# Sums of the stage between scan and attention one piece ahead, with three buffers

## The diff under test

VectorE makes the first join ahead of the loop, and in each turn of the loop joins piece st + 1 before it goes on with piece st. `a`, `q` and `xn` get three buffers, and the waits that guard them look three pieces back.

```diff
-        NR = 4
+        NR, AR, XR = 4, 3, 3
...
-        xn = s.sb("xn", [128, 2, WC])
+        xn = s.sb("xn", [128, XR, WC])
...
-        a = [s.sb(f"a{i}", [128, WC]) for i in range(2)]
-        q = [s.sb(f"q{i}", [128, 2, TT]) for i in range(2)]
+        a = [s.sb(f"a{i}", [128, WC]) for i in range(AR)]
+        q = [s.sb(f"q{i}", [128, 2, TT]) for i in range(AR)]
...
-                if st >= 2:
-                    sp.wait_ge(z_done, st - 1)
+                if st >= XR:
+                    sp.wait_ge(z_done, st - XR + 1)
...
-                if st >= 2:
-                    pool.wait_ge(c_full, st - 1)
-                    pool.wait_ge(z_full, st - 1)
+                if st >= AR:
+                    pool.wait_ge(c_full, st - AR + 1)
+                    pool.wait_ge(z_full, st - AR + 1)
...
-                if st >= 2:
-                    pool.wait_ge(z_done, st - 1)
+                if st >= AR:
+                    pool.wait_ge(z_done, st - AR + 1)
...
+            join(0)
             for st in range(S):
                 j = (st - HALF) // 2
-                join(st)
+                if st + 1 < S:
+                    join(st + 1)
                 if st < HALF:
                     put_z(st)
```

More of the change, by code:

```diff
@@ L958, in mid_phase @@
         nat_here = [s.sem(f"nat_here{i}") for i in range(NR)]
-        tur_here, xn_here, x1_out = ([s.sem(f"{n}{i}") for i in range(2)] for n in ("tur_here", "xn_here", "x1_out"))
+        tur_here, x1_out = ([s.sem(f"{n}{i}") for i in range(2)] for n in ("tur_here", "x1_out"))
+        xn_here = [s.sem(f"xn_here{i}") for i in range(XR)]
         n_done, b_done, a1_done, a_done, c_full, z_full, sq_done, var_full, ln_done, rs_done, t_done, xb_done, z_done = (
@@ L1006, in load_xn @@
                 u, c = divmod(st, NCH)
-                if st >= 2:
-                    sp.wait_ge(z_done, st - 1)
-                sp.dma_start(xn[rows(st), st % 2, :], xnd[u][:, c * WC:c * WC + WC]).then_inc(xn_here[st % 2], 16)
+                if st >= XR:
+                    sp.wait_ge(z_done, st - XR + 1)
+                sp.dma_start(xn[rows(st), st % XR, :], xnd[u][:, c * WC:c * WC + WC]).then_inc(xn_here[st % XR], 16)
             for u in range(U):
@@ L1021, in _ @@
                 pool.wait_ge(nat_here[st % NR], 48 * (st // NR) + 48)
-                if st >= 2:
-                    pool.wait_ge(c_full, st - 1)
-                    pool.wait_ge(z_full, st - 1)
-                pool.tensor_tensor(a[st % 2][:, :], nat[st % NR][:, 0, :], nat[st % NR][:, 1, :], ALU.add).then_inc(n_done, 1)
+                if st >= AR:
+                    pool.wait_ge(c_full, st - AR + 1)
+                    pool.wait_ge(z_full, st - AR + 1)
+                pool.tensor_tensor(a[st % AR][:, :], nat[st % NR][:, 0, :], nat[st % NR][:, 1, :], ALU.add).then_inc(n_done, 1)
                 pool.wait_ge(tur_here[u % 2], 32 * (u // 2) + 32)
-                if st >= 2:
-                    pool.wait_ge(z_done, st - 1)
+                if st >= AR:
+                    pool.wait_ge(z_done, st - AR + 1)
                 v1, v3 = turned(tur[u % 2][0], c * WC, WC), turned(tur[u % 2][1], c * WC, WC)
-                pool.tensor_tensor(flat(q[st % 2][:, :, :]).rearrange("p (a b) -> p a b", b=W), v1, v3, ALU.add).then_inc(b_done, 1)
+                pool.tensor_tensor(flat(q[st % AR][:, :, :]).rearrange("p (a b) -> p a b", b=W), v1, v3, ALU.add).then_inc(b_done, 1)
         @block.tensor
@@ L1038, in center @@
                 for n in range(2):
-                    mm = pe.matmul(ps_c[:, n, 0:TT], cen_d[:, :], a[st % 2][:, n * TT:n * TT + TT], start=True, stop=True)
+                    mm = pe.matmul(ps_c[:, n, 0:TT], cen_d[:, :], a[st % AR][:, n * TT:n * TT + TT], start=True, stop=True)
                 mm.then_inc(c_full, 1)
@@ L1045, in mix_out @@
                 for n in range(2):
-                    mm = pe.matmul(ps_z[:, n, 0:TT], flat(mix[:, :, :]), a[st % 2][:, n * TT:n * TT + TT], start=True, stop=True)
+                    mm = pe.matmul(ps_z[:, n, 0:TT], flat(mix[:, :, :]), a[st % AR][:, n * TT:n * TT + TT], start=True, stop=True)
                 mm.then_inc(z_full, 1)
@@ L1051, in variance @@
                 for n in range(2):
-                    mm = pe.matmul(ps_c[:, n, 0:TT], keep["ones_c"][:, :], q[st % 2][:, n, :], start=True, stop=True)
+                    mm = pe.matmul(ps_c[:, n, 0:TT], keep["ones_c"][:, :], q[st % AR][:, n, :], start=True, stop=True)
                 mm.then_inc(var_full, 1)
@@ L1155, in scale_skip @@
             def scale_skip(st):
-                act.wait_ge(xn_here[st % 2], 16 * (st // 2) + 16)
-                v = xn[rows(st), st % 2, :]
+                act.wait_ge(xn_here[st % XR], 16 * (st // XR) + 16)
+                v = xn[rows(st), st % XR, :]
                 act.activation(v, v, ACT.Identity, scale=skip[rows(st), 0:1], bias=bz[rows(st), 0:1]).then_inc(xb_done, 1)
@@ L1161, in square @@
                 act.wait_ge(c_full, st + 1)
-                act.activation(q[st % 2][:, :, :], ps_c[:, :, 0:TT], ACT.Square).then_inc(sq_done, 1)
+                act.activation(q[st % AR][:, :, :], ps_c[:, :, 0:TT], ACT.Square).then_inc(sq_done, 1)
             def spread(st):
                 act.wait_ge(var_full, st + 1)
-                act.activation(q[st % 2][:, :, :], ps_c[:, :, 0:TT], ACT.Ln, scale=C / D, bias=keep["eps"][:, 0:1]).then_inc(ln_done, 1)
+                act.activation(q[st % AR][:, :, :], ps_c[:, :, 0:TT], ACT.Ln, scale=C / D, bias=keep["eps"][:, 0:1]).then_inc(ln_done, 1)
                 act.wait_ge(ln_done, st + 1)
-                act.activation(q[st % 2][:, :, :], q[st % 2][:, :, :], ACT.Exp, scale=-0.5).then_inc(rs_done, 1)
+                act.activation(q[st % AR][:, :, :], q[st % AR][:, :, :], ACT.Exp, scale=-0.5).then_inc(rs_done, 1)
             def square_z(j):
@@ L1268, in join @@
                 dve.wait_ge(n_done, st + 1)
-                dve.scalar_tensor_tensor(a[st % 2][:, :], nat[st % NR][:, 2, :], d_sum[:, 0:1], a[st % 2][:, :],
+                dve.scalar_tensor_tensor(a[st % AR][:, :], nat[st % NR][:, 2, :], d_sum[:, 0:1], a[st % AR][:, :],
                                          ALU.mult, ALU.add).then_inc(a1_done, 1)
@@ L1272, in join @@
                 dve.wait_ge(b_done, st + 1)
-                dve.tensor_tensor(a[st % 2][:, :], a[st % 2][:, :], flat(q[st % 2][:, :, :]), ALU.add).then_inc(a_done, 1)
+                dve.tensor_tensor(a[st % AR][:, :], a[st % AR][:, :], flat(q[st % AR][:, :, :]), ALU.add).then_inc(a_done, 1)
             def put_z(st):
@@ L1278, in put_z @@
                 dve.wait_ge(rs_done, st + 1)
-                dve.tensor_tensor(q[st % 2][p, :, :], q[st % 2][p, :, :], ps_z[p, :, 0:TT], ALU.mult).then_inc(t_done, 1)
+                dve.tensor_tensor(q[st % AR][p, :, :], q[st % AR][p, :, :], ps_z[p, :, 0:TT], ALU.mult).then_inc(t_done, 1)
                 dve.wait_ge(t_done, st + 1)
                 dve.wait_ge(xb_done, st + 1)
-                dve.tensor_tensor(z_at(st), flat(q[st % 2][p, :, :]), xn[p, st % 2, :], ALU.add).then_inc(z_done, 1)
+                dve.tensor_tensor(z_at(st), flat(q[st % AR][p, :, :]), xn[p, st % XR, :], ALU.add).then_inc(z_done, 1)
             def scale_x1(j):
```

## The program it belongs to

```python
ys = ys + xs * Ds.reshape(1, K, Di, 1)
y = ys[:, 0] + ys[:, 2, :, ::-1]
y2 = ys[:, 1] + ys[:, 3, :, ::-1]
y = y + y2.reshape(B, Di, Wd, H).transpose(0, 1, 3, 2).reshape(B, Di, L)
y = y.reshape(B, Di, H, Wd).transpose(0, 2, 3, 1)
y = _ln(y, og, ob)
return y @ out_W            # _ss2d, once for each of 4 branches

outs = [_ss2d(xi, ...) + skip_scale * xi for xi in branches]
y = jnp.concatenate(outs, -1)
y = _ln(y, ln_g, ln_b)
y = y @ proj_W + proj_b
...
t = t + _L1_attn_ref(_ln_t(t))
```

## Baseline

| | us |
|---|---|
| median of three runs (6230.7 to 6233.6) | 6231.31 |
| the profiled execution | 6226.87 |
| its span | 6225.1 |
| first and last center matmul of the stage start at | 4126.1, 4500.4 |
| join, first operation (L1269): 24 times, mean | 1.617 |
| join, second operation (L1273): 24 times, mean | 2.381 |
| put_z (L1279, L1282): 24 times each, means | 0.952, 0.967 |
| GpSimd's first sum (L1025): 24 times, mean | 1.803 |
| GpSimd's turned sum (L1030): 12 times each from two images, means | 3.391, 3.228 |
| GpSimd's idle time ahead of L1025 for loads, 9 waits | 85.7 |

### Its profile

How to read it: one execution, slowest core, us unless ns; L and a number is a source line. 1 busy time by engine, 2 the same in 40 slices (tenths; PEclk the granted TensorE clock), 3 DMA queues, 4 the chain that set the end, 5 groups by cost and what they waited for, 6 DMA issues and landing times. The chain is left out here.

```text
span 6225.1 us, 82889 instructions
## 1 busy us (share of the span) xinstructions
PE 5172.3 (83%) x21636; PEld 3440.7 (55%) x21636; DVE 4219.0 (68%) x4057; ACT 3776.3 (61%) x8178; POOL 4230.1 (68%) x2702
## 2 busy tenths in 40 slices
PE   4666389999899898988988989945699999975997
PEld 2333155555555555555555555522368888844776
DVE  3666589999999999999999999944431111143433
ACT  2655488888888888888888888822332222222233
POOL 0565589999999999999999999943214444412343
PEclk8888599999999999999999999977899999985898
DMA  3444477777777777777777777743200000013213
GB/s 96 150 183 182 186 240 251 247 249 250 242 251 242 246 245 245 246 249 242 252 236 251 246 247 249 248 153 137 98 16 0 0 0 0 0 40 105 71 58 129
DMA packets 390221, 1054.77 MB, mean 169 GB/s; under 512 B 51214, under 2 KB 81967, under 8 KB 385664
## 3 DMA queue, kind: packets, MB, share of 16 engines
q1 hardware_dynamic: 375536, 1019.18, 50.0%
q0 software_dynamic: 7584, 20.72, 1.1%
q10 hardware_dynamic: 6640, 9.74, 0.4%
HBM read 873.95 MB, written 175.51 MB: 169 GB/s over the span
## 5 line engine op out<-in xcount | busy, mean ns | idle before, releaser
L910 POOL TENSOR_TENSOR scan_hc<-scan_h,scan_c_rep 128x768 f32<-128x768 f32 x1536 | 2749.3, 1822 | 235.3 <-PE scan_ps_y L741 177.1
L741 PE MATMUL scan_ps_y<-scan_hc,keep_ident 128*128 128x512 f32 (+1 forms) x6144 | 2215.7, 488 | 23.6 <-ACT scan_y L776 23.3
L875 DVE TENSOR_TENSOR_SCAN scan_h<-scan_da,scan_h,scan_ps_p 128x768 f32<-128x768 f32 x896 | 1568.0, 1795 | 0.0
L741 PEld LDWEIGHTS scan_ps_y<-scan_hc,keep_ident 128*128 128x128 f32 x6144 | 1065.7, 190 | 822.4 <-issue 737.3
L793 ACT ACTIVATE scan_warm<-scan_du_t 128x128 f32<-128x128 f32 x4608 | 1423.6, 388 | 35.7 <-PE scan_ps_p L732 29.7
L832 ACT ACTIVATE scan_da<-scan_dd,layer_a_neg 128x768 f32<-128x768 f32 x1344 | 1184.6, 922 | 4.6 <-issue 3.3
L732 PE MATMUL scan_ps_p<-keep_ident,scan_warm 128*128 128x128 f32 x4608 | 646.1, 277 | 225.0 <-DVE scan_h L875 224.2
L1456 POOL TENSOR_TENSOR attn_e_lo<-attn_e,attn_e_hi 128x512 fp32r<-128x512 f32 x324 | 417.6, 1289 | 601.3 <-DVE attn_e_hi L1447 601.3
L875 DVE TENSOR_TENSOR_SCAN scan_h<-scan_da,scan_ps_p 128x768 f32<-128x768 f32 x448 | 758.6, 1735 | 2.0 <-ACT scan_da L832 2.0
L732 PEld LDWEIGHTS scan_ps_p<-keep_ident,scan_warm 128*128 128x128 f32 x4608 | 531.6, 141 | 374.3 <-issue 163.8
L854 DVE TENSOR_TENSOR scan_ps_p<-scan_ps_p,scan_dd 128x768 f32<-128x768 f32 x576 | 547.1, 950 | 185.9 <-PE scan_ps_p L724 184.3
(11 more groups left out here) (328 smaller groups left out, 7018.8 us busy)
## 6 DMA issues: line engine op xcount, KB each, us to landing
scan_c_rep<-bc_dram SPq DMA_DIRECT2D x1536, 384.0 KB, 4.2
scan_dd<-dd_dram SPq DMA_DIRECT2D x96, 768.0 KB, 5.6
scan_b_rep<-bc_dram SPq DMA_DIRECT2D x192, 384.0 KB, 4.8
dd_dram<-delta_de SPq DMA_DIRECT2D x96, 384.0 KB, 6.6
dd_dram<-delta_du SPq DMA_DIRECT2D x96, 384.0 KB, 15.8
y_dram<-scan_y SPq DMA_DIRECT2D x96, 384.0 KB, 4.5
mid_nat<-y_dram SPq DMA_DIRECT2D x48, 384.0 KB, 4.5
delta_img<-xn_dram SPq DMA_DIRECT2D x16, 576.0 KB, 10.2
```

What stands on the lines that cost most here:

```text
L741: mm = pe.matmul(ps_y[:, lo:hi], keep["ident"][:, :], hc[t % HR][:, lo:hi], start=n == 0, stop=n == N - 1)
L875: dve.tensor_tensor_scan(view(h[n]), view(x), view(y), start, ALU.mult, ALU.add).then_inc(scan_done, 1)
L910: pool.tensor_tensor(hc[t % HR][:, :], h[t % N][:, :], c_rep[t % CR][:, :], ALU.mult).then_inc(hc_done, 1)
```

## A guess before measuring

It took the chain of one piece through four engines, not any engine, to bound the stage. Of 168.2 us of waits, 147 could go; less 27 given back leaves 120, about 6111 us, range 6075 to 6160.

## Measured

The kernel now needs 2.2% less time.

The changed kernel takes 6090.27 us (median of four runs, 6087.03 to 6103.51); the kernel before takes 6231.24 (four runs). The ratio is 0.9777, with a 95% interval of 0.9760 to 0.9794: 141 us less. The profiled execution took 6087.03 us, its span is 6085.3 us, 139.8 less than before.

A forecast was written before the change was run, and what follows sets the result against it.

The forecast's parts named there:

- At most about 147 of the 168.2 us of wait can go: TensorE's 24 waits for the sums: all but the Ln in each can go, at most about 147 us.
- The 22 us: The Ln of about 0.9 us that stays in each of TensorE's 24 waits for the sums.
- A piece of the first half falls from 15.5 to about 8 us: First half of the stage: a piece takes about 8 us, so loads must come nearly twice as fast.
- Late loads: First half: faster loads needed, and each unit's first piece waits behind a whole turned image; 12 us given back.
- VectorE's new order: Second half: the sum stands ahead of unit_length and scale_centered, on which ScalarE waits, with TensorE two thirds busy; 15 us back.
- these 27 us: The 12 us of the first half and 15 of the second, taken off the gain of 147.
- A higher granted clock would add to the gain: TensorE, when busier, may get a higher clock, which would add to the gain; no size given.
- GpSimd's turned sums still hold VectorE's, mostly off the path: VectorE's sum, 3.39 us beside a turned sum and 0.96 alone, is still held, but now mostly off the path.
- Slower if loads stall put_z behind a waiting sum: Late loads for most pieces make each of 24 lose a microsecond net: about 6255 us; chance of slower 0.03.

## Afterwards

### Why the prediction was right, and where its sum was short

The forecast was 120 us less, 6111 us; measured were 141 less, 6090. The main cause is the order: with VectorE's sums taken one piece ahead, center waits for the Ln of the piece before and no longer for Exp, put_z (which writes z) and both sums in turn. TensorE's wait for the sums fell from 168.2 to 32.0 us, and the order alone, with two buffers as before, took 104 of the 141 us (ratio 0.9838, 0.9822 to 0.9855), while three buffers without the order took none (1.0000, 0.9990 to 1.0009).

- *At most about 147 of the 168.2 us of wait can go, since an Ln of 0.9 us stays in each of the 24 waits (22 us).* The ceiling held: the wait for sums fell by 136.2 us. The 22 us were too many: TensorE waited 5.4 us for the Ln, in five pieces of the first half, and in the second half it wasn't idle ahead of center from its second piece on. The first-to-last time of the stage fell by 143.7, because more than the wait got shorter (below).
- *A piece of the first half falls from 15.5 to about 8 us.* The twelve steps from one center to the next took 97.2 us (4134.09 to 4231.30), 8.1 each, where they took 14.6 in the mean. That the number fits is in part luck. The forecast kept 8.1 us from center to the end of the Ln and counted on next to no wait behind it; measured were 6.2 us, with matmuls at a higher clock, and 1.9 of wait. In the second half the eleven steps took 12.0 each in place of 17.9.
- *Late loads (12 us, first half) and VectorE's new order (15 us, second half) give back 27 us, which leaves 120.* In size the total held: the Ln and these 27 would have left 22 + 27 = 49 us of idle TensorE, and 54.2 were left, so idle time fell by 115.6. That too is partly luck, as two terms missed in opposite ways. Of the 35.4 us idle in the first half, 28.4 were waits for the sums in place of the 12 taken, which the small wait for the Ln made up for. Only 15.5 of them, three waits of 5.1 to 5.3 us, stood at the first piece of a unit (one branch of one image), behind late loads; four more, 12.9 us, stood at other pieces, where GpSimd's sums held VectorE's (below). In the second half 18.8 us were left, 4.6 of them as before, so the 15 held: ScalarE waits 12.0 us there, none before, for unit_length, a step of the projection that VectorE now does behind the next piece's sums, and TensorE 11.9 for ScalarE.
- *A higher granted clock would add to the gain.* This is the step that was short: the text named the clock and put no number into the sum. The stage's matmuls took 27.4 us less, at 0.85 and 0.94 of full speed after 0.70 and 0.82, and 115.6 + 27.4 is the 143 measured in the stage. The trace of before had the price: a center matmul took 0.88 us in the mean, one of the variance, of the same shape, 0.50. When matmuls without use were put into the waits of the kernel before, up to near the next center, its time fell by 30 us (ratio 0.9954, 0.9937 to 0.9971) with the order unchanged. That bears out the size of this term and bounds it: in the changed kernel the clock rose with no matmul added, by the overlap, and a higher clock without the overlap can't stand in for it.
- *GpSimd's turned sums still hold VectorE's, mostly off the path.* They do hold them: the second sum took 0.96 us alone and up to 3.5 beside GpSimd after the change too, and put_z's second operation, which reads two tensors from SBUF, went from 0.967 to 1.357 us in the mean, while its first, with one of its inputs in PSUM, stayed at 0.951. The Trainium skill, GPSIMD Engine Reference, section 1 (Specifications), says that GpSimd shares its SBUF interfaces with VectorE and contends with its instructions that have two SBUF inputs; the trace agrees. In the first half this is more on the path than the forecast had it: seven of TensorE's eight waits for the sums end with a second sum of 2.44 to 3.48 us. Had these taken 0.96, center would have started 1.5 to 2.5 us earlier each time (no earlier than the Ln lets it), some 13 of the 32.0 us; this is an estimate from those sums' durations and the starts of center, and no run isolates it.
- *Slower if loads stall put_z behind a waiting sum.* With the order changed and two buffers of a, q and xn as before, this did start: VectorE's sums, ahead of put_z, waited 40.5 us for GpSimd's first sums, and GpSimd 124.6 for loads. It cost some of the gain, not the gain. With the third buffer of xn alone added the kernel took 6105.48 us against 6235.73 (0.9789, 0.9771 to 0.9806), and those 40.5 us were gone. What the third buffers of a and q bring on top of it the times don't tell apart from nothing.

### What to carry to other kernels

When no engine is full and one waits each time for another's next-item work, look at what stands ahead of that work in the engine's own list: moving two operations one item ahead took 1.6% off a whole kernel, and 2.2% with the third buffers. A loop item ahead needs its inputs an item ahead too, and where loads share one queue, the wait for one buffer can set how early all of them start, even if it is the smallest: a third copy of `xn` brought GpSimd's wait for other loads from 124.6 to 27.2 us. Price the matmuls at both of TensorE's clock levels when idle time goes away: a fifth of the gain in this stage (27.4 of 143 us) was that.

### What the runs showed of the hardware

TensorE's matmuls ran at two levels of its clock. These are two stretches of the changed kernel, one behind the last piece and one at the center of a piece that had waited 5.09 us for its sums (time; busy of PE, PEld, DVE, ACT, POOL; granted clock; DMA share; GB/s):

```profile
4374.00:4425.00 51.00, 51.00 (x160) 29.98 (x158) 21.07 (x30) 28.20 (x48) 0.00 (x0) 1.00 0.08 32
4206.66:4209.50 2.84, 2.84 (x5) 1.63 (x6) 2.81 (x2) 0.00 (x0) 2.84 (x2) 0.50 0.03 12
```

At the granted clock of 1.00, which is 2.4 GHz, a matmul of 384 columns shows 486 ns, the fastest seen; at 0.50, which is 1.2 GHz, the four of that center took 2.93 us, where they take 1.45 at best. Which level they got went with what the engine had done before. Three matmuls without use, added to the kernel before ahead of each center, which left 5.7 to 6.5 us of idle time ahead of center in the first half, left its matmuls at 845 ns in the mean (879 without them); seven in the first half and five in the second, which left 2.2 us in the mean, brought them to 672. Their number and how near they reached changed together, and nearness alone doesn't settle it: behind the same 2.29 us of idle time four centers took 2.93, 2.49, 2.18 and 1.56 us. The Trainium skill, TensorE: Matmul & The Clock Gate, Part 1, says that the array is throttled by default and that activity releases it; the rows agree.

GpSimd pays for the meeting with VectorE as well. Its turned sum took 2.7 us in the set-up, where VectorE stood idle, some 3.4 to 3.5 where it met VectorE's sums, and 4.44 at the longest (at 4199.59), when the end of put_z and a whole first sum of VectorE, at its usual 1.00 us, fell into it.

VectorE's operations stretch in the stage's set-up as well. With three buffers GpSimd sums a third piece while VectorE still prepares weights, and two of VectorE's small steps take longer. The timeline of the changed kernel has them:

```profile
4118.47 1.88 POOL L1026 TENSOR_TENSOR mid_a<-mid_nat 128x768 f32<-128x768 f32 x1 [0.24 <-DMA mid_nat<-xs_dram]
4118.61 1.82 DVE L1328 TENSOR_SCALAR mid_cen_other<-keep_ones_c 128x128 f32<-128x128 f32 x1
4120.31 2.74 POOL L1031 TENSOR_TENSOR mid_q<-f_hi 128x768 f32<-128x768 f32 x1
4120.35 3.12 DVE L1330 TENSOR_SCALAR mid_g_proj<-mid_proj_w,keep_ln_g 128x256 f32<-128x256 f32 x2
```

The same two took 0.21 and 0.60 us before, with GpSimd idle beside them: 4.1 us more in a list that TensorE's first matmuls wait for. In the two kernels with the new order but two buffers of a and q they took 0.2 and 0.6 us again, and the first center came 37.4 and 35.4 us after the first load, where it came after 40.6; with three buffers and the old order the second step alone stretched, to 2.1 us.
